# Two expert stages: another order of routing and scattering, rows of the first tiles loaded by the stage in front, first weights in two parts

### Which function is being tuned?

```
layer 0: key = softmax(x1 @ router), the two experts with the highest probability
         y = sum over both of p_e * ( gelu(x1 @ w1[e]) @ w2[e] )         256 -> 512 -> 256
layer 1: key = x1 . wr + br, expert = floor(key) mod 8
         y = act(x1 @ W1[e] + b1[e]) @ W2[e] + b2[e]                      256 -> 1024 -> 256
```

### What does the change do?

`ROUTE` says at which step of the layer 0 attention a group is routed; two numbers of its third group become smaller by one. GpSimd scatters one block of the second group ahead of its last addition (`base`), and the third group ahead of its wait for the last normalised rows. In layer 1 counts, places and keys come in another order; a normalisation of the second group comes earlier on ScalarE, and those of the third group and of half the fourth move from ScalarE to VectorE. `load_first_tiles` takes the place of `load_first_weights`: it issues the first tile's weights (in layer 1 the first half and the biases), waits for all scatters, issues the rows of the first two tiles, and behind them the second tile's weights (in layer 1 the other half of the first tile's). The expert stage no longer loads those rows, and waits for the two parts of the weights apart. What is loaded and computed in all stays the same.

```diff
-ROUTE = {"logits": (9, 13, 17, 21), "shift": (10, 14, 18, 22), "choose": (11, 15, 19, 23), "mark": (12, 16, 20, 23), "place": (13, 17, 21, 24),
+ROUTE = {"logits": (9, 13, 17, 21), "shift": (10, 14, 18, 22), "choose": (11, 15, 19, 23), "mark": (12, 16, 19, 23), "place": (13, 17, 20, 24),
          "weigh": (15, 24, 24, 24)}
...
             def _(sp):
                 prefetch(sp)
                 sp.wait_ge(table_ready, 1)
-                load_first_weights(sp, net, "l0_ffn_experts")
+                load_first_tiles(sp, net, "l0_ffn_experts")
...
                 pool.wait_ge(base_ready, GROUPS - 1)
                 for n in range(NB * (GROUPS - 2), last):
                     after.normalise(nc.gpsimd, pool.wait_ge, n, normed[:, n, :], normed[:, n, :], x_ready)
+                route.scatter_pool(pool, normed, of_group(1), [NB])
                 base(GROUPS - 1)
-                route.scatter_pool(pool, normed, of_group(1))
+                route.scatter_pool(pool, normed, of_group(1), range(NB + 1, 2 * NB))
+                route.scatter_pool(pool, normed, of_group(2))
                 pool.wait_ge(x_ready, SEQUENCES)
-                for g in range(2, GROUPS):
-                    route.scatter_pool(pool, normed, of_group(g))
+                route.scatter_pool(pool, normed, of_group(GROUPS - 1))
...
-    def scatter_pool(self, pool, source, of):
...
+    def scatter_pool(self, pool, source, of, blocks=None):
...
-        for n in range(of.start, of.stop):
+        for n in blocks or range(of.start, of.stop):
...
+ROWS_AHEAD_OF_BLOCK = 2
+FIRST_READY = {"l0_ffn_experts": 16, "l1_ffn": 48}
+BEHIND_ROWS = {"l0_ffn_experts": 16, "l1_ffn": 32}
...
+def first_rows(net, name):
+
+    if name in FIRST_READY:
+        return [net.ctx_room[0][:, 2 + t:3 + t, :] for t in range(ROWS_AHEAD_OF_BLOCK)]
+    return []
...
+def load_first_tiles(sp, net, name):
+
+    route, params, cols = net.routing, net.params[name + "_experts"], EXPERT_COLS[name]
+    rooms = first_weights(net, name)
+
+    def place_of(t):
+        return sp.value_load(route.table[0:1, 1, t:t + 1], min_val=0, max_val=(EXPERTS - 1) * cols)
+
+    both, biases = rooms[0]
+    n = both.shape[1]
+    at = place_of(0)
+    if biases is None:
         sp.dma_start(both, params[:, bass.ds(at, n)]).then_inc(net.first_weights, 16)
-        if biases is not None:
-            sp.dma_start(biases, params[:, n:][:, bass.ds(at, cols - n)]).then_inc(net.first_weights, 16)
+    else:
+        sp.dma_start(both[:, 0:n // 2], params[:, bass.ds(at, n // 2)]).then_inc(net.first_weights, 16)
+        sp.dma_start(biases, params[:, n:][:, bass.ds(at, cols - n)]).then_inc(net.first_weights, 16)
+    at_row = [sp.value_load(route.table[0:1, 0, t:t + 1], min_val=0,
+                            max_val=EXPERTS * ROWS + (route.tiles - 1) * route.tile)
+              for t in range(ROWS_AHEAD_OF_BLOCK)]
+    sp.wait_ge(net.scattered, 16 * SEQUENCES * (route.rows_moved + route.top_k))
+    for t, room in enumerate(first_rows(net, name)):
+        sp.dma_start(room, net.slots_dram[bass.ds(at_row[t], route.tile), :].rearrange(
+            "(j p) d -> p j d", p=P)).then_inc(net.rows_ahead[t], 16)
+    if biases is None:
+        at = place_of(1)
+        sp.dma_start(rooms[1][0], params[:, bass.ds(at, n)]).then_inc(net.behind_rows, 16)
+    else:
+        sp.dma_start(both[:, n // 2:], params[:, n // 2:][:, bass.ds(at, n // 2)]).then_inc(net.behind_rows, 16)
...
         def load_x(t):
-            if t >= self.x_rooms:
+            if t >= len(self.rows_ahead) + self.x_rooms:
                 sp.wait_ge(self.xT_in_psum, t - self.x_rooms + 1)
             row[t] = sp.value_load(self.table[0:1, 0, t:t + 1], min_val=0,
                                    max_val=EXPERTS * ROWS + (self.tiles - 1) * self.tile)
-            sp.dma_start(self.xt[t % self.x_rooms][:], self.tile_rows(row[t])).then_inc(
-                self.x_loaded[t % self.x_rooms], 16)
+            if t >= len(self.rows_ahead):
+                sp.dma_start(self.x_of(t), self.tile_rows(row[t])).then_inc(self.x_loaded[self.x_room(t)], 16)
...
         def turn(t):
-            pe.wait_ge(self.x_loaded[t % self.x_rooms], 16 * (t // self.x_rooms + 1))
+            if t < len(self.rows_ahead):
+                pe.wait_ge(net.rows_ahead[t], self.rows_ahead_ready)
+            else:
+                pe.wait_ge(self.x_loaded[self.x_room(t)], 16 * ((t - len(self.rows_ahead)) // self.x_rooms + 1))
...
-                                      self.xt[t % self.x_rooms][:, j, f * P:(f + 1) * P], net.ident[:])
...
             if t < len(self.first):
-                pe.wait_ge(net.first_weights, self.first_ready)
+                if t:
+                    pe.wait_ge(net.behind_rows, self.behind_rows)
+                else:
+                    pe.wait_ge(net.first_weights, self.first_ready)
...
+            if t == 0 and len(self.first) == 1:
+                pe.wait_ge(net.behind_rows, self.behind_rows)
...
                     sums(g)
+                    if g == GROUPS - 1:
+                        count(0)
                     if g + 1 < GROUPS:
                         turn_unit(g + 1)
                     turn_context(g)
                     if g:
                         turn_wkv(g - 1)
-                count(0)
+                count(1)
                 output(GROUPS - 1)
                 turn_wkv(GROUPS - 1)
-                for i in range(1, GROUPS):
-                    count(i)
+                count(2)
+                count(3)
...
@@ -2343,19 +2395,20 @@
                     exponential(g)
                     if g:
                         normalise(g - 1, g, turns.LN1, x1_ready)
+                    if g == GROUPS - 1:
+                        normalise(g - 2, g, turns.LN2, x2_ready)
                     if g + 1 < GROUPS:
                         take_unit(g + 1)
                     take_context(g)
                     if g:
                         sigmoid(g - 1)
-                    if g >= 2:
+                    if 2 <= g < GROUPS - 1:
                         normalise(g - 2, g, turns.LN2, x2_ready)
                     if g + 2 < GROUPS:
                         arrive(g + 2)
                 normalise(GROUPS - 1, GROUPS, turns.LN1, x1_ready)
                 sigmoid(GROUPS - 1)
-                normalise(GROUPS - 2, GROUPS, turns.LN2, x2_ready)
-                normalise(GROUPS - 1, GROUPS + 1, turns.LN2, x2_ready)
...
+                def normalise(g, i, blocks):
+
+                    turns.wait(dve, i)
+                    for b in blocks:
+                        ts(x_of(g)[:, b, :], x_of(g)[:, b, :], turns.scale(i, turns.LN2, b),
+                           turns.bias(i, turns.LN2, b), ALU.mult, ALU.add).then_inc(x2_ready, 1)
...
+                place(0)
+                keys_of(1)
+                choose(1)
                 second(GROUPS - 2)
-                place(0)
+                place(1)
                 residual(GROUPS - 1)
                 turns.roots(chain, GROUPS)
-                keys_of(1)
-                choose(1)
+                normalise(GROUPS - 2, GROUPS, range(NB))
+                keys_of(2)
                 second(GROUPS - 1)
-                place(1)
+                choose(2)
                 turns.roots(chain, GROUPS + 1)
-                keys_of(2)
-                choose(2)
+                place(2)
+                normalise(GROUPS - 1, GROUPS + 1, range(2, NB))
                 keys_of(3)
-                place(2)
                 choose(3)
                 place(3)
                 route.table_dve(chain)
```

More of the change, by code:

```diff
@@ L1642, in first_weights @@
     if name == "l0_ffn_experts":
-        return [(room[:, 2048 * t:2048 * (t + 1)], None) for t in range(2)], 32
+        return [(room[:, 2048 * t:2048 * (t + 1)], None) for t in range(2)]
     if name == "l1_ffn":
[L1645 to L1653, removed]
-        sp.dma_start(both, params[:, bass.ds(at, n)]).then_inc(net.first_weights, 16)
-        if biases is not None:
-            sp.dma_start(biases, params[:, n:][:, bass.ds(at, cols - n)]).then_inc(net.first_weights, 16)
+        return [(room[:, 0:4096], net.ctx_room[0][:].rearrange("p b d -> p (b d)")[:, 0:8 + D])]
@@ new lines, in first_weights @@
+    return []
+def first_rows(net, name):
+    if name in FIRST_READY:
+        return [net.ctx_room[0][:, 2 + t:3 + t, :] for t in range(ROWS_AHEAD_OF_BLOCK)]
+    return []
+def load_first_tiles(sp, net, name):
[7 more added lines that the diff above has]
+    if biases is None:
+        sp.dma_start(both, params[:, bass.ds(at, n)]).then_inc(net.first_weights, 16)
+    else:
[13 more added lines that the diff above has]
+        sp.dma_start(both[:, n // 2:], params[:, n // 2:][:, bass.ds(at, n // 2)]).then_inc(net.behind_rows, 16)
@@ L1673, in __init__ @@
         self.tiles, self.tile = TILE_COUNTS[name], TILE_ROWS[name]
-        self.first, self.first_ready = first_weights(net, name)
```

(21 more changed lines are left out.)

### What does the profiler show before the change?

The page is one execution under the profiler, slowest core; times in us unless marked ns, Lnnn a source line. Parts: engine busy times, 40 slices in busy tenths (PEclk is TensorE's granted clock), DMA queues, the critical chain, the costliest instruction groups (busy, mean ns, idle before and its releaser), DMA issues. The chain is left out here.

```text
span 2412.0 us, 37158 instructions
## 1 busy us (share of the span) xinstructions
PE 2017.8 (84%) x14090; PEld 1439.9 (60%) x14107; DVE 1443.2 (60%) x2863; ACT 939.3 (39%) x1548; POOL 784.7 (33%) x555
## 2 busy tenths in 40 slices
PE   7997765883996795499877879998898989788998
PEld 6775553662895584499545664684343434355887
DVE  3885884566233567211375455235799999999333
ACT  3433423430111344133333431113676666655443
POOL 1221331225002111100313014105588798977200
PEclk8999987996898788799888999999999999999999
DMA  5217001002896110699200003393210110300000
GB/s 168 80 41 258 28 23 50 2 20 87 318 381 230 42 36 12 261 347 384 68 1 28 2 2 124 113 270 98 79 40 31 35 37 17 102 9 1 10 10 18
DMA packets 104577, 232.65 MB, mean 96 GB/s; under 512 B 10000, under 2 KB 77456, under 8 KB 95568
## 3 DMA queue, kind: packets, MB, share of 16 engines
q1 hardware_dynamic: 95664, 208.24, 24.5%
q0 software_dynamic: 7680, 20.98, 2.7%
q10 hardware_dynamic: 1056, 1.05, 0.1%
HBM read 174.27 MB, written 55.97 MB: 95 GB/s over the span
## 5 line engine op out<-in xcount | busy, mean ns | idle before, releaser
L4211 POOL TENSOR_TENSOR l_attn_ring<-l_attn_ring,l_attn_c_rows 128x1024 f32<-128x1024 f32 x128 | 302.1, 2360 | 77.0 <-DVE l_attn_ring L4023 70.0
L4023 DVE TENSOR_TENSOR_SCAN l_attn_ring<-bank,l_attn_ring 128x512 f32<-128x512 f32 x256 | 299.1, 1210 | 21.6 <-ACT bank L3827 17.1
L3583 PE MATMUL bank<-l_attn_ring,identity 128*128 128x512 f32 x512 | 243.9, 599 | 17.4 <-POOL l_attn_ring L4211 13.9
L3827 ACT ACTIVATE bank<-l_attn_step,l_attn_minus_exp_a_log 128x508 f32<-128x508 f32 x256 | 173.7, 685 | 156.1 <-DVE l_attn_ring L4023 155.6
L170 PE MATMUL bank<-x_features,weights 128*128 128x512 f32 x416 | 200.0, 620 | 14.8 <-ACT l_attn_silu_z L3741 4.9
L3583 PEld LDWEIGHTS bank<-l_attn_ring,identity 128*128 128x128 f32 x512 | 95.3, 191 | 124.0 <-issue 97.3
L4017 DVE TENSOR_TENSOR l_attn_ring<-l_attn_step_times_input,bank 128x1024 f32<-128x1024 f32 x128 | 153.3, 1197 | 1.8 <-issue 1.3
L576 DVE TENSOR_REDUCE negmax_slots<-bank 128x16 f32<-128x2048 f32 x48 | 109.8, 2287 | 59.1 <-PE bank L462 58.7
L170 PEld LDWEIGHTS bank<-x_features,weights 128*128 128x128 f32 x416 | 79.2, 197 | 107.0 <-issue 88.2
L179 PE MATMUL bank<-weights,x_features 128*128 128x256 f32 (+1 forms) x336 | 101.0, 457 | 8.1 <-ACT weights L3857 3.3
L556 ACT ACTIVATE l_xattn_probs<-bank 128x2048 f32<-128x2048 f32 x32 | 60.1, 1877 | 101.9 <-PE bank L462 101.9
(11 more groups left out here) (747 smaller groups left out, 4424.0 us busy)
## 6 DMA issues: line engine op xcount, KB each, us to landing
l_attn_tile_weights<-l_ffn_experts SPq DMA_DIRECT2D x22, 2180.0 KB, 10.0
ffn_experts_tile_weights<-l_ffn_experts_experts SPq DMA_DIRECT2D x37, 1024.0 KB, 8.2
expert_slots<-zeros SPq DMA_DIRECT2D x8, 2048.0 KB, 11.7
l_attn_c_rows<-state_outputs SPq DMA_DIRECT2D x64, 256.0 KB, 3.3
l_ffn_tile_weights<-l_ffn_experts SPq DMA_DIRECT2D x23, 512.0 KB, 4.6
expert_slots<-residual_sum SPq DMA_DIRECT2D x62, 128.0 KB, 8.7
expert_slots<-zeros SPq DMA_DIRECT2D x1, 5888.0 KB, 27.6
l_ffn_tile_x<-expert_slots SPq DMA_DIRECT2D x23, 256.0 KB, 4.3
```

Source lines behind the costliest of these rows:

```text
L3583: mm = pe.matmul(net.banks[SUMS[j]][:], net.ident[:], ring[n % 4][:, j, :], start=s == 0, stop=s == STATES - 1)
L3827: nc.scalar.activation(by_seq(net.banks[DECAY[j]][:])[:, :, 1:], by_seq(dt[:, m, :])[:, :, 1:], ACT.Exp, scale=a[:, m * STATES + s:m * STA ...
L4023: nc.vector.tensor_tensor_scan(ring[n % 4][:, j, :], net.banks[DECAY[j]][:], ring[n % 4][:, j, :], 0.0, ALU.mult, ALU.add).then_inc(state_ ...
L4211: tt(ring[n % 4][:], ring[n % 4][:], c_row[:, n % STATES, :].unsqueeze(1).broadcast_to([P, 2, T]), ALU.mult).then_inc(out_ready, 1)
```

### How long did it take before?

| what | before |
|---|---|
| time, median of 3 runs (lowest to highest) | 2413.99 us (2406.01 to 2425.81) |
| the profiled execution: its own time, its span | 2413.81 us, 2412.0 us |
| PE, DVE, ACT, POOL busy | 84%, 60%, 39%, 33% |
| 600 to 760 us (expert stage of layer 0): PE busy, DMA share | 148.64 of 160 us, 0.91 |
| 940 to 993 us (end of the routing of layer 1): PE, DVE, POOL busy | 7.35, 33.47, 15.73 of 53 us |
| 993 to 1160 us (expert stage of layer 1): PE busy, DMA share, granted clock | 163.61 of 167 us, 0.91, 0.99 |

### What was predicted before the run?

Two gaps between stages were taken to wait for GpSimd's last scatter and its landing; 2.5 us (layer 0 third group) + 0.5 (layer 0 rows ahead) + 5 (layer 1) = 8 us off 2414, so 2406 us, range 2397 to 2414.

### Faster or slower?

The kernel needs nearly the same time, 0.47% less.

| what | before | after |
|---|---|---|
| time, median of 19 runs (lowest to highest) | 2414.84 us (2406.01 to 2429.15) | 2407.07 us (2396.85 to 2412.69) |
| the profiled execution: its own time, its span | 2413.81 us, 2412.0 us | 2399.57 us, 2397.8 us |
| PE, DVE, ACT, POOL busy | 84%, 60%, 39%, 33% | 84%, 60%, 39%, 33% |

The ratio is 0.9953, with a 95% interval of 0.9938 to 0.9968: faster by 7.7 to 15.0 us, 11.3 us by the ratio and 7.8 us by the medians. Busy times hardly moved (PE 2017.8 and 2017.7 us); what went away is idle time at two places.

The account below looks back on a forecast made before the run.

Parts of the forecast that it names:

- What bounds the kernel there: At two gaps between stages TensorE has nothing to do; everything waits for GpSimd's last scatter and its landing.
- A stage that begins earlier ends earlier by about as much: Both expert stages behind the gaps, nearly full on TensorE and DMA, should end earlier by about as much as they begin.
- Layer 0, 2.5 us from the earlier third group: Third group placed a step earlier, ready for GpSimd without its 2.93 us wait; fourth group's routing loses about a microsecond: 2.5 us.
- Layer 0, 0 to 1 us from the loads: Rows loaded ahead gain little: a small job still holds TensorE, SyncE keeps the front stage open until scatters land.
- Layer 1, routing 1.5 us and last scatter 3 us earlier: VectorE fills 4.48 us of idle with the second group's routing, ending routing about 1.5 us earlier; last scatter moves about 3.
- Layer 1, "half the weights in front", TensorE 5 us earlier in all: Layer 1 expert stage: half the weights in front and rows issued by the front stage start TensorE about 5 us earlier.
- The feared slower way: SyncE's wait, row loads and second weights part end each front stage later; 3 us lost per gap, about 2420 us.

### Why the prediction came out right in the total, and where its steps missed

The main cause of the measured outcome, 2414.84 to 2407.07 us, lies in layer 1: between fixed events of the traces (from VectorE's first row of routing keys to the end of GpSimd's last scatter, and from there to the end of the expert stage) it is 7.9 us shorter. With the layer 1 part alone the kernel took 2408.08 us beside 2418.78 of before (ratio 0.9964, 0.9942 to 0.9986), with the layer 0 part alone 2414.55 (0.9991, 0.9970 to 1.0012). Two things act in layer 1, of about 4 us each. The new order of routing brings the last scatter 3.9 us nearer to that first key row at like granted clock (58.3 to 54.5 us): before, the last eight scatters ran in a row behind the places of the third group, after, only the last four behind those of the fourth. And the last scatter no longer stands behind the first weights: it lands 2.4 us after its issue instead of 7.2, and the expert stage ends 184.8 us after the last scatter's end instead of 188.8. The kernel before with only the weights moved behind the scatters landed them in 2.4 us and ended that stage after 185.0 us; the kernel with the layer 0 part alone, which leaves layer 1 as it was, repeated the old 7.2 and 188.6 us. Each of these is a single trace, and they agree.

The forecast was 2406 us, 8 us less, from 2397 to 2414; the time lies 1 us from it, and the ratio puts the gain at 11.3 us. That it lies so near is in part luck: of the 8 us, 3 were counted in layer 0, where the stage's end shows 0.9 at most, and 5 in layer 1, where it shows 7.9. Point by point:

- **What bounds the kernel there** (everything waits for the last scatter and its landing): right. SyncE's wait at the end of the layer 1 attention stage fell from 8.5 to 0.2 us, and PE's busy time stayed at 2018 us.
- **A stage that begins earlier ends earlier by about as much:** wrong in size at both places. In layer 0 TensorE began 2.0 us earlier after the first scatter (80.2 to 78.2 us), but the stage ended only 0.9 us earlier (236.47 to 235.53), and not earlier at all with the layer 0 part alone (236.9). In layer 1 it began 9.5 us earlier (3.9 up to the last scatter, 5.6 behind it), and the stage ended 7.9 us earlier.
- **Layer 0, 2.5 us from the earlier third group:** the scatters ended 2.9 us earlier (70.9 to 68.0 us from the first). The wait in front of the third group did not vanish, it went from 2.93 to 2.27 us: the scatters of the second group moved up too, and a wait of 0.96 us for the fourth group came in, whose places were ready 0.8 us later after the first scatter (56.7 us before, 57.5 after). Above the sum nonetheless, since the two scatters placed ahead of the addition take 2.5 us of the work behind it.
- **Layer 0, 0 to 1 us from the loads:** the size holds only with the old order of routing. SyncE's three issues keep the front stage open 0.9 us longer than GpSimd's drain, its last instruction there (599.96 us, SyncE 600.9), so the first turn gains 2.0 us where the scatters gained 2.9. But with the new order and the old loads the scatters landed in 6.4 us instead of 3.6 and the turn stayed at 80.2 us. So beside the new order the loads are worth 2.0 us at the first turn, since 1 MB less stands among the last scatters; with the old order they are worth 0.2 us (80.2 to 80.0).
- **Layer 1, routing 1.5 us and last scatter 3 us earlier:** right in the mechanism, too small. VectorE's idle time of 4.48 us is gone. At like clock the table came 2.1 us earlier (its last instruction started 56.2 and then 54.1 us from the first key row) and the last scatter 3.9 us.
- **Layer 1, "half the weights in front", TensorE 5 us earlier in all:** the largest miss, in size and in part in the carrier. TensorE began 9.5 us earlier. In the whole change no half stands in front: the last scatter moved by 3.9 us and the table by 2.1, so the weights are now issued after it, and whether half or all of them follow, it lands in 2.4 us. The split and the rows loaded ahead do start TensorE 2.4 us sooner after the last scatter (8.8 to 6.4 us), but the stage ends no sooner with them (184.6 and 184.8 us): its DMA share is 0.92, and the other half of the weights is moved in front of the next tile's, for which TensorE then waits. With the old order, where half the weights do stand in front, the step holds by itself: the scatter landed in 5.5 us and the stage ended after 185.1 us instead of 188.8. So either the new order or the new loads gives the second 4 us, and the two do not add up.
- **The feared slower way** (each front stage held longer by SyncE, about 2420 us): its mechanism is there in layer 0, with 0.9 us. In layer 1 SyncE is the last at 979.3 us, only 0.5 us behind the drain, because the drain itself moved from 8.2 to 4.0 us behind the last scatter's end.

The sum of the distances to the stages' ends is 0.9 us in layer 0 and 7.9 in layer 1, 8.8 us, inside the measured 7.7 to 15.0. Three things stay open. In layer 0 the expert stage takes from 156.3 to 160.2 us from its first turn, though all kernels run the same tiles there. It was longest where the new loads met the old order, 3.7 us more than before, which fits that this kernel was no faster (2414.09 us beside 2413.92) in spite of its 3.7 us in layer 1; no run shows what sets this length. The times don't show that the new order alone is enough: with the old loads it took 2410.85 us beside 2413.92 (0.9982, 0.9959 to 1.0005), an interval that holds no gain at all as well. And the whole change with all first weights ahead of the rows was timed at 0.9989 (0.9967 to 1.0011), where its distances (3.9 and 4.7 us in layer 1, none in layer 0) would give 0.9964, just outside that interval; what the split is worth in the time stays open.

The Trainium skill, DMA: Bandwidth & Descriptors, section "Queues, rings and completion order", has a rule on such a wait: a DMA engine changes between queues only after a whole packet of descriptors. The trace agrees in part: for 3.3 us behind the last scatter 1.05 MB of weights moved and none of the scatter's packets, and with 1 MB instead of 2 MB issued just in front the landing took 5.5 us instead of 7.2. But once the scatter's packets began, weights and scatter went on in turn, 16 and 17 packets in 0.78 us on 16 engines, and not one behind the other.

### What carries over to other kernels?

A large load that is issued just ahead of small transfers which end a stage costs their landing, and with it the end of that stage. Look at which of the two is issued first, in the time of issue and not in the program, and let the small one go out first; splitting the large one helps only where it can't be moved behind. Where the stage behind is full on DMA, an earlier first instruction of TensorE is not a gain: measure from the last common event to the stage's end. Two remedies for one wait do not add up. And compare traces in stretches of like granted clock, or a gain of 3.9 us is read as 0.4.

### What did the runs show of the hardware that was not expected?

- A scatter of 128 rows landed 2.4 us after its issue with nothing in front, 5.5 us with 1 MB and 7.2 us with 2 MB of loads issued just ahead on another queue, in packets of 8 and 16 KB. In the last case 79 of the 128 packets of weights started before the scatter's first, in both traces that have this order; then the two queues took turns.
- GpSimd's drain at the end of a stage waits for its scatters: it ended 1.3 to 2.6 us after the last landing in every run, in layer 1 8.2 us after the last scatter's end with 2 MB in front, 6.6 us with 1 MB and 4.0 us with nothing.
- The same instructions of the layer 1 attention stage were granted 0.69, 0.62 or 0.56 of the clock (the mean of a stretch over the two levels, 1 at 2.4 GHz and 0.5 at 1.2 GHz) in the traces of three kernels that run them alike, and took 54.9, 58.3 or 62.0 us. The part of that stage in front of it, from the last gather on, took 72.0 us at 0.88 and 78.3 us at 0.85. If the executions of one kernel differ as these traces do, that is 13 of the 23 us between the lowest and the highest time of the kernel before; no run shows it for one kernel.
